# A language-model tower on one core: the mean of the embedding norm moved to ScalarE, the running maximum of x2 kept in 32 columns, and the maxima across partitions taken by TensorE transpositions and one VectorE pass

## The chip, the cores and the metric

The kernel runs on one NeuronCore of a Trainium2 chip. The metric is the device time of one launch in microseconds (us); lower is better. Engines are named as the profile names them: PE is TensorE's matmul side and PEld its weight load, DVE is VectorE, ACT is ScalarE, POOL is GpSimd and SP is SyncE. A name with a q behind it (POOLq) is the engine's instruction queue.

## The reference

Sixteen rows of 1024 tokens go through one layer of a small language model, 256 wide. In short form:

```python
h = norm(gene_emb[ids] + leaky(expression MLP) @ W2 + b2 + pos_emb) * gamma + beta      # embedding
x1 = layernorm(h)
v = x1 @ Wv.T                                             # over the 1024 positions of a row:
h = h + real(cumsum(v * rotors) * conj(rotors)) @ Wo.T    # rotors = exp(i * t * freqs)
x = act_qdq(layernorm(h))                                 # "x2": 16 bit, one scale for the whole tensor
up, gate = act_qdq(x @ q4(w_up).T), act_qdq(x @ q4(w_gate).T)     # 768 wide
gate = act_qdq(gate * u16(sigmoid(gate)))
o = act_qdq(gate * up)
return h + o @ q4(w_down).T
```

`act_qdq` divides by max(|x|)/32767 over the whole tensor, rounds and multiplies back. Each such scale needs the largest absolute value over all 16,384 tokens before its consumer may begin. `q4` rounds weights to 4 bits in blocks of 32.

## The kernel before

The tokens are cut into 32 chunks of 512 (`NC`, `CH`), each held as 4 tiles of 128 tokens (`TPC`) by 256 features. The work runs as stages, each a block with one hand-written instruction stream for each engine, ordered by semaphores. A block ends with all engines meeting, and the next begins after it.

- `prepare` (to about 87 us) builds tables and the rounded weights. DVE finds the largest weight of each partition and matrix (`wtop`, 128 x 3); POOL's `partition_all_reduce` (line 326) gives every partition the maximum over the 128 (`wall`), from which DVE makes powers of two.
- `attend` (about 87 to 652 us) makes the embedding, its norm, the attention-like scan, the second residual and x2. It is a software pipeline: at step n, the parts g, a, s, b, c, r, d, e of the code work on chunks n, n-1, ... n-7. In part s, DVE adds the gathered embedding (line 638, with the row sums in `ln_emb.total`), makes `ln_emb.mean` (line 674) and from it `centred` (line 683); ACT squares and takes the root (lines 499, 503). In part b, POOL adds beta (line 480), ACT squares the result with `ln_attn.mean` and takes the root, DVE inverts it (line 623, `ln_attn_inv`). In part c, DVE scans (line 633); in part r, POOL multiplies by the sine (`back_im`, line 471) and adds (`read`, line 476), DVE multiplies by the cosine (`back_re`, line 716). In part e, DVE reduces x2t to `chunk_max` (128 x 1, line 662) and folds it into column 0 of `w.largest` (line 689).
- `gate_up` (652 to 1166 us) loads x2t back, rounds it and multiplies with both weights; `gated_of_largest_gate` is a short block of 1-column operations that finds the largest possible gated value; `gated_max` is skipped by a branch with these inputs; `hidden` (1176 to 1531 us) makes the product of gate and up; `down` (1531 us to the end) multiplies it with w_down and adds the residual.
- Each of these four blocks begins with a `Scales` object. POOL's `partition_all_reduce` spreads the maximum of one or two columns of `w.largest` over all partitions (line 750; in `gated_of_largest_gate` a second one at line 936), then DVE makes scale, inverse and products from it in a chain of 1-column operations (lines 763 to 769), each waiting for the one before.

In `hidden`, POOL's `hd_sigq` (line 1126) rounds the sigmoid for each of the 96 units; its queue first runs `factors.reduce`. DVE there does three operations for each unit (lines 1144, 1136, 1156). In `down`, ACT rounds (line 1218), DVE splits into two halves (lines 1254, 1256), PE multiplies (lines 1241 to 1243).

Of the kernel before, what the change touches and what calls it, by code (L numbers as in the profile page):

```python
# [22 lines left out]
ACT = mybir.ActivationFunctionType  # L23
# [4 lines left out]
RMAX = bass.bass_isa.ReduceOp.max  # L28

P = 128  # L30
# [95 lines left out]

def prepare(nc, io, w, dram):
    with ExitStack() as ctx:
# [27 lines left out]
        wtop, wall, wpow, wfac = (sb(name, [P, 3], F32) for name in ("wtop", "wall", "wpow", "wfac"))  # L156
        whalf = [sb(f"whalf{m}", [P, 2, WW], F16) for m in range(3)]
# [14 lines left out]
        def _(dve):  # L172
# [74 lines left out]
            dve.wait_ge(wall_ready, 1)  # L247
            link(dve.tensor_scalar(wpow[:, :].bitcast(I32), wall[:, :].bitcast(I32), 0x7F800000, None,
# [55 lines left out]
        def _(pool):  # L304
# [56 lines left out]
        def _(pe):  # L361
# [5 lines left out]
            pe.wait_ge(ident_ready, 3)  # L367
            for m in range(3):
# [19 lines left out]
def attend(nc, io, w, dram):  # L388
    with ExitStack() as ctx:
# [28 lines left out]
        chunk_max = sb("chunk_max", [P, 1])  # L418
# [76 lines left out]
        def _(act):  # L495
# [20 lines left out]
            def step(g, a, s, b, c, r, d, e):  # L516
# [102 lines left out]
        def _(dve):  # L619
# [22 lines left out]
            def step(g, a, s, b, c, r, d, e):  # L642
# [90 lines left out]
class Scales:  # L733
# [6 lines left out]
    def __init__(self, w, name, sb, sem, column, width, real, scale, inv, products):  # L740
        self.largest = w.largest[:, column:column + width]
# [3 lines left out]
        self.every = sb(f"{name}_every", [P, width])[:, :]  # L745
        self.reduced, self.done = sem(f"{name}_reduced"), sem(f"{name}_factors")
        self.steps = 2 + (0 if real is None else 2) + len(products)

    def reduce(self, pool):
        pool.partition_all_reduce(self.every, self.largest, P, RMAX).then_inc(self.reduced, 1)  # L750

    def compute(self, dve):
# [8 lines left out]
        dve.wait_ge(self.reduced, 1)  # L761
# [26 lines left out]
def gate_up(nc, w, dram, xhi, xlo):  # L788
# [4 lines left out]
    with ExitStack() as ctx:  # L793
# [19 lines left out]
        factors = Scales(w, "sx", sb, sem, 0, 1, None, X_SCALE, X_INV,  # L813
# [3 lines left out]

        @block.gpsimd
        def _(pool):
            factors.reduce(pool)  # L820
# [35 lines left out]
        def _(pe):  # L856
# [9 lines left out]

            run_steps(pe, step, OFFSETS, UNROLL, FIRST, LAST)
# [41 lines left out]
def gated_of_largest_gate(nc, w):  # L909
# [8 lines left out]
    with ExitStack() as ctx:  # L918
# [6 lines left out]
        top, gate, real = sb("gt_top", [P, 1]), sb("gt_gate", [P, 1], I16), sb("gt_real", [P, 1])  # L925
        sig, sigq = sb("gt_sig", [P, 1]), sb("gt_sigq", [P, 1], U16)
        top_ready, gate_done = sem("gt_top_ready"), sem("gt_gate_done")
        sig_done, dve_step = sem("gt_sig_done"), sem("gt_step")
        f = w.factor
        factors = Scales(w, "sgu", sb, sem, 1, 2, G_REAL, G_SCALE, G_INV, [])  # L930
# [419 lines left out]
```

## Time and profile before

| | us |
|---|---|
| median of 3 runs (lowest to highest) | 1819.44 (1813.27 to 1820.43) |
| the profiled execution, its own time | 1820.55 |
| the profiled execution, span from first to last instruction | 1818.7 |
| mean granted TensorE clock | 0.968 |
| busy: PE, DVE, ACT, POOL | 1503.0, 1408.1, 1024.8, 528.2 |
| `attend`, roughly | 87 to 652 |
| `gate_up` | 652 to 1166 |
| the two blocks between | 1166 to 1176 |
| `hidden` | 1176 to 1531 |
| `down` | 1531 to 1819 |

The profile is of one execution; its times count from the first instruction. The busy shares are averages over stages that have different limits, so each stage is read by itself.

### The profile page before, as it was taken

To read this page: it belongs to the slowest core of one execution; us is meant where nothing else is said; L and a number is where in the kernel's file an instruction comes from. 1 tells how busy PE (TensorE), PEld (TensorE's weight loads), DVE (VectorE), ACT (ScalarE), POOL (GpSimd) and SP (SyncE) were. 2 spreads that over 40 slices of the span, in tenths; PEclk is the share of its full clock that TensorE was granted. 3 is DMA by queue.
4 is the path that set the end of the run, shared out by engine and by line. 5 is a ranking of instruction groups with operands and counts; after the bars stand their busy time and mean duration, and the time that the engine had idled before them with its cause. 6 is when DMAs were issued, how large, how long until landed. Compare 5 with 4: busy or idle time off the path is not lost. (4 is left out here: it accounts for less than half of the span.)

```text
span 1818.7 us, 26979 instructions
## 1 busy us (share of the span) xinstructions
PE 1503.0 (83%) x8174; PEld 900.6 (50%) x8174; DVE 1408.1 (77%) x2174; ACT 1024.8 (56%) x1877; POOL 528.2 (29%) x344
## 2 busy tenths in 40 slices
PE   0178888888888659999999999687877871999998
PEld 0146666666666424444444444233333330888887
DVE  6749999999999737777777777479999996445444
ACT  1357999888988522222222222189999994233332
POOL 4048878777877400000000000022222221000000
PEclk9989999999999879999999999899999996999999
DMA  3012323322222123333333333268888886788886
GB/s 119 2 50 67 106 101 106 106 94 101 95 103 99 70 93 132 134 137 129 138 138 138 138 138 127 98 219 300 300 301 302 300 302 245 259 324 316 306 315 245
DMA packets 107217, 308.92 MB, mean 170 GB/s; under 512 B 18848, under 2 KB 36775, under 8 KB 107047
## 3 DMA queue, kind: packets, MB, share of 16 engines
q1 hardware_dynamic: 84134, 274.85, 41.8%
q0 software_dynamic: 6144, 16.79, 3.2%
q10 hardware_dynamic: 16896, 16.78, 2.7%
q8 instruction: 19, 0.31, 0.1%
q14 instruction: 24, 0.19, 0.0%
HBM read 156.48 MB, written 151.88 MB: 170 GB/s over the span
## 5 line engine op out<-in xcount | busy, mean ns | idle before, releaser
L850 ACT ACTIVATE gu_up<-gu_ps 128x1024 f32<-128x1024 f32 x96 | 98.3, 1024 | 370.7 <-PE gu_ps L784 370.7
L782 PE MATMUL gu_ps<-xhi,ffn 128*128 (+1 forms) x768 | 291.7, 380 | 15.4 <-DVE xlo L890 15.4
L783 PE MATMUL gu_ps<-xlo,ffn 128*128 (+1 forms) x768 | 291.6, 380 | 0.0
L784 PE MATMUL gu_ps<-xhi,ffn 128*128 (+1 forms) x768 | 291.6, 380 | 0.0
L1241 PE MATMUL dn_ps<-ffn,dn_hi 128*128 128x256 f16 x768 | 210.9, 275 | 45.5 <-DVE dn_lo L1256 45.3
L782 PE MATMUL hd_ps<-xhi,ffn 128*128 (+1 forms) x384 | 147.4, 384 | 80.9 <-ACT hd_gate L1105 66.6
L1242 PE MATMUL dn_ps<-ffn,dn_hi 128*128 128x256 f16 x768 | 210.7, 274 | 0.0
L1243 PE MATMUL dn_ps<-ffn,dn_lo 128*128 128x256 f16 x768 | 210.6, 274 | 0.0
L1218 ACT ACTIVATE dn_int<-dn_prod,factor 128x3072 int16<-128x3072 f32 x32 | 91.3, 2855 | 191.8 <-DMA dn_prod<-prod_scratch 95.4
L1126 POOL TENSOR_SCALAR hd_sigq<-hd_sig 128x1024 uint16<-128x1024 f32 x96 | 101.1, 1053 | 245.6 <-DVE hd_gated L1144 216.1
L572 PE MATMUL ps_out<-wo,read 128*128 128x256 f32 x512 | 123.6, 396 | 39.3 <-POOL read L476 39.3
L488 POOL DMA_INDIRECT gene<-in_gene_emb,ids x128 | 144.9, 1132 | 37.0 <-issue 30.5
L750 POOL PARTITION_ALL_REDUCE sgu_every<-largest x1 | 0.4, 370 | 506.3 <-SPq L918 506.3
L783 PE MATMUL hd_ps<-xlo,ffn 128*128 (+1 forms) x384 | 146.5, 382 | 0.0
L784 PE MATMUL hd_ps<-xhi,ffn 128*128 (+1 forms) x384 | 146.5, 382 | 0.0
L572 PEld LDWEIGHTS ps_out<-wo,read 128*128 128x128 f32 x512 | 98.0, 196 | 77.6 <-POOL read L476 34.2
L1144 DVE SCALAR_TENSOR_TENSOR hd_gated<-hd_sigq,factor,hd_gate 128x1024 int16<-128x1024 uint16 x96 | 122.2, 1273 | 16.0 <-POOL hd_sigq L1126 16.0
L471 POOL TENSOR_TENSOR back_im<-memory,sin 128x1024 f32<-128x1024 f32 x32 | 108.2, 3383 | 83.6 <-DVE memory L633 83.6
L612 PE MATMUL ps_v<-x1t,wv 128*128 128x512 f32 x256 | 118.4, 605 | 14.8 <-ACT x1t L514 14.8
L876 DVE TENSOR_REDUCE gu_unit_max<-gu_ps 128x1 f32<-128x1024 f32 x96 | 117.5, 1224 | 16.6 <-PE gu_ps L784 9.2
L895 DVE TENSOR_REDUCE gu_unit_max<-gu_up 128x1 f32<-128x1024 f32 x64 | 78.1, 1220 | 66.7 <-ACT gu_up L850 66.7
L782 PEld LDWEIGHTS gu_ps<-xhi,ffn 128*128 128x128 f16 x768 | 75.3, 98 | 106.6 <-DVE xlo L890 15.8
(171 smaller groups left out, 3346.2 us busy)
## 6 DMA issues: line engine op xcount, KB each, us to landing
up_scratch<-gu_up SPq DMA_DIRECT2D x96, 512.0 KB, 2.6
hd_up<-up_scratch SPq DMA_DIRECT2D x96, 512.0 KB, 4.0
prod_scratch<-hd_prod SPq DMA_DIRECT2D x96, 512.0 KB, 2.9
dn_prod<-prod_scratch SPq DMA_DIRECT2D x32, 1536.0 KB, 8.6
h_scratch<-h SPq DMA_DIRECT2D x32, 512.0 KB, 2.6
x2t_scratch<-x2t SPq DMA_DIRECT2D x32, 512.0 KB, 2.7
gu_xin<-x2t_scratch SPq DMA_DIRECT2D x32, 512.0 KB, 4.0
dn_res<-h_scratch SPq DMA_DIRECT2D x32, 512.0 KB, 4.1
```

The source lines that it names most:

```text
L471: pool.tensor_tensor(back_im[:, :, :], memory[:, r.s2, 1, :, :], w.sin[:, :, CH * r.s2:CH * (r.s2 + 1)], ALU.mult).then_inc(im_done, 1)
L488: pool.indirect_dma_start(gene[:, a.s2, i, :], None, io["gene_emb"], bass.IndirectOffsetOnAxis(ap=ids[:, a.s2, i:i + 1], axis=0))\
L572: mm = pe.matmul(ps_out[:, i * H:(i + 1) * H], read[:, r.s2, h, i * P:(i + 1) * P], w.wo[:, h, :], start=(h == 0), stop=(h == KH - 1))
L612: mm = pe.matmul(ps_v[:, o * CH:(o + 1) * CH], w.wv[:, h, o * P:(o + 1) * P], x1t[:, h, :], start=(h == 0), stop=(h == KH - 1))
L782: pe.matmul(ps[:, i * CH:(i + 1) * CH], wa, hi, start=(h == 0), stop=False)
L783: pe.matmul(ps[:, i * CH:(i + 1) * CH], wa, lo, start=False, stop=False)
L784: mm = pe.matmul(ps[:, i * CH:(i + 1) * CH], wb, hi, start=False, stop=(h == KH - 1))
L876: dve.tensor_reduce(unit_max[:, 0, u:u + 1], ps[u][:, :], AX_X, ALU.max, apply_absolute_value=True).then_inc(gate_max, 1)
L1144: dve.scalar_tensor_tensor(out=gated[:, u, :], in0=sigq[:, u, :], scalar=w.factor[:, A_INV:A_INV + 1], in1=gate[:, u, :], op0=ALU.mult, op ...
L1241: pe.matmul(dst, hi, wa, start=(k == 0), stop=False)
L1242: pe.matmul(dst, hi, wb, start=False, stop=False)
L1243: mm = pe.matmul(dst, lo, wa, start=False, stop=(k == KI - 1))
```

## The change

Four things are done.

1. The mean of the embedding norm leaves DVE. ACT makes it with one activation (Copy, scale -1/H, 128 x 4), just before it squares the same chunk.
2. `chunk_max` has 32 columns. DVE writes the maximum of each chunk to its own column, and reduces the 32 columns into `w.largest[:, 0]` once, in the last step. The fold in every step, and the two waits around it, go.
3. All six `partition_all_reduce` instructions go. In their place PE transposes each column, broadcast to 128 x 128 by a zero step, into PSUM, so that every partition holds all 128 values; DVE reduces them along the free axis. In `gated_of_largest_gate` the two reductions become one of three columns. In `prepare` the weights' three columns are done the same way.
4. In `hidden` and the other blocks, the transpositions stand at the head of PE's queue, and nothing of the scales is left in POOL's. The identity tile `w.ident` is kept for the whole kernel.

```diff
+def spread_columns(pe, ps, columns, width, ident):
+    for i in range(width):
+        mm = pe.transpose(ps[:, i * P:(i + 1) * P], columns[:, i:i + 1].to_broadcast([P, P]), ident[:, :])
+    return mm
...
# prepare
             dve.wait_ge(wall_ready, 1)
+            link(dve.tensor_reduce(wall[:, :], psW[:, :].rearrange("p (m q) -> p m q", q=P), AX_X, ALU.max))
...
-            pool.wait_ge(dve_step, mark["wtop"])
-            pool.partition_all_reduce(wall[:, :], wtop[:, :], P, RMAX).then_inc(wall_ready, 1)
...
             pe.wait_ge(ident_ready, 3)
+            pe.wait_ge(dve_step, mark["wtop"])
+            spread_columns(pe, psW, wtop, 3, w.ident).then_inc(wall_ready, 1)
...
# attend
-        chunk_max = sb("chunk_max", [P, 1])
+        chunk_max = sb("chunk_max", [P, NC])
...
                 if s:
                     act.wait_ge(ln_emb.total_done, TPC * (s.c + 1))
+                    wait(act, centred_done, TPC * s.c)
+                    act.activation(ln_emb.mean[:, :], ln_emb.total[:, :], ACT.Copy, scale=-1.0 / H)\
+                       .then_inc(ln_emb.mean_done, 1)
                     squared(ln_emb, s, 1, emb, ln_emb.total, H, 0)
...
                 if e:
-                    wait(dve, largest_done, e.c)
                     dve.wait_ge(x2t_done, KH * (e.c + 1))
-                    dve.tensor_reduce(chunk_max[:, :], x2t[:, e.s2, :, :].rearrange("p h t -> p (h t)"), AX_X, ALU.max,
+                    dve.tensor_reduce(chunk_max[:, bass.ds(e.c, 1)], x2t[:, e.s2, :, :].rearrange("p h t -> p (h t)"), AX_X, ALU.max,
...
-                if s:
-                    dve.wait_ge(ln_emb.total_done, TPC * (s.c + 1))
-                    dve.tensor_scalar(ln_emb.mean[:, :], ln_emb.total[:, :], -1.0 / H, None, ALU.mult)\
-                       .then_inc(ln_emb.mean_done, 1)
...
-                if e:
-                    dve.wait_ge(max_done, e.c + 1)
-                    dve.tensor_tensor(w.largest[:, 0:1], w.largest[:, 0:1], chunk_max[:, :], ALU.max)\
-                       .then_inc(largest_done, 1)
+                if e and not d:
+                    dve.wait_ge(max_done, NC)
+                    dve.tensor_reduce(w.largest[:, 0:1], chunk_max[:, :], AX_X, ALU.max).then_inc(largest_done, 1)
...
# Scales
-    def reduce(self, pool):
-        pool.partition_all_reduce(self.every, self.largest, P, RMAX).then_inc(self.reduced, 1)
+    def reduce(self, pe):
+        spread_columns(pe, self.ps, self.largest, self.width, self.ident).then_inc(self.spread, 1)
...
-        dve.wait_ge(self.reduced, 1)
+        dve.wait_ge(self.spread, 1)
+        link(dve.tensor_reduce(self.all[:, :], self.ps[:, 0:self.width * P].rearrange("p (w q) -> p w q", q=P),
+                               AX_X, ALU.max))
...
# gate_up and down: on PE, before its steps; hidden the same, where POOL had it
-        @block.gpsimd
-        def _(pool):
-            factors.reduce(pool)
...
+            factors.reduce(pe)
             run_steps(pe, step, OFFSETS, UNROLL, FIRST, LAST)
...
# gated_of_largest_gate
-        @block.gpsimd
-        def _(pool):
-            factors.reduce(pool)
-            pool.partition_all_reduce(top[:, :], w.largest[:, 3:4], P, RMAX).then_inc(top_ready, 1)
+        @block.tensor
+        def _(pe):
+            factors.reduce(pe)
...
-            act.wait_ge(top_ready, 1)
             factors.ready(act)
...
# hidden, POOL's queue
-            factors.reduce(pool)
             run_steps(pool, step, OFFSETS, UNROLL, FIRST, LAST)
```

## Rows read from the trace of the kernel before

**Rows 1.** Stage `hidden`: us, then PE, PEld, DVE, ACT, POOL busy (x count), PEclk, DMA share, GB/s
```profile
1193.00:1531.00 338.00, 250.35 (x1088) 101.12 (x1086) 335.66 (x289) 304.44 (x279) 100.08 (x95) 0.97 0.85 292
```

**Rows 2.** Timeline of DVE, 400 to 420 us: start, us, engine, line, tiles [idle before <-releaser]
```profile
401.03 0.18 DVE L623 RECIPROCAL ln_attn_inv<-ln_attn_sd 128x4 f32<-128x4 f32 x1 [0.44 <-ACT ln_attn_sd L503]
...
413.64 0.91 DVE L674 TENSOR_SCALAR ln_emb_mean<-ln_emb_total 128x4 f32<-128x4 f32 x1
...
416.43 0.12 DVE L689 TENSOR_TENSOR largest<-largest,chunk_max 128x1 f32<-128x1 f32 x1
416.99 0.18 DVE L623 RECIPROCAL ln_attn_inv<-ln_attn_sd 128x4 f32<-128x4 f32 x1 [0.44 <-ACT ln_attn_sd L503]
```

**Rows 3.** Timeline of ACT, 400 to 420 us
```profile
414.55 0.51 ACT L499 ACTIVATE squares<-h,ln_attn_mean 128x256 bf16<-128x256 f32 x1 [0.47 <-POOL h L480]
...
416.66 0.30 ACT L503 ACTIVATE ln_attn_sd<-ln_attn_square,eps 128x4 f32<-128x4 f32 x1
```

**Rows 4.** Timeline of POOL, 400 to 420 us
```profile
406.31 3.40 POOL L471 TENSOR_TENSOR back_im<-memory,sin 128x1024 f32<-128x1024 f32 x1 [1.89 <-DVE memory L633]
409.84 2.36 POOL L476 TENSOR_TENSOR read<-back_re,back_im 128x1024 f32<-128x1024 f32 x1
412.15 2.37 POOL L480 TENSOR_TENSOR h<-h,beta 128x1024 f32<-128x1024 f32 x1
```

**Rows 5.** Lines 750, 480, 1126 and 308: duration ns min/median/max, first and last start us
```profile
L750 POOLq MODIFY_POOL_CONFIG  x4: 11/11/11, 652.0 to 1531.5; - x4
...
L480 POOLq MODIFY_POOL_CONFIG  x2: 32/32/32, 101.2 to 101.2; - x2
...
L1126 POOLq MODIFY_POOL_CONFIG  x2: 11/11/11, 1184.3 to 1184.3; - x2
...
L308 POOLq MODIFY_POOL_CONFIG  x2: 11/11/11, 1.2 to 1.3; - x2
```

**Rows 6.** Timeline at the start of `gate_up`
```profile
659.72 0.38 POOL L750 PARTITION_ALL_REDUCE sx_every<-largest  x1 [27.07 <-issue]
...
660.90 2.19 ACT L843 ACTIVATE gu_xint<-gu_xin,factor 128x1024 int16<-128x1024 f32 x2 [12.28 <-DVE factor L769]
```

**Rows 7.** DMA issues, 651 to 652.1 us: the first load, issued at 651.78, KB, us to landing
```profile
gu_xin<-x2t_scratch SPq DMA_DIRECT2D x1, 512.0 KB, 4.4
```

**Rows 8.** Timeline at the start of `gated_of_largest_gate`
```profile
1166.42 0.37 POOL L750 PARTITION_ALL_REDUCE sgu_every<-largest  x1 [506.33 <-SPq L918]
```

**Rows 9.** Timeline at the start of `hidden`
```profile
1182.93 1.15 ACT L1109 ACTIVATE hd_sig<-hd_gate,factor 128x1024 f32<-128x1024 int16 x1
...
1191.78 1.04 POOL L1126 TENSOR_SCALAR hd_sigq<-hd_sig 128x1024 uint16<-128x1024 f32 x1 [14.90 <-issue]
```

**Rows 10.** Timeline at the start of `down`
```profile
1540.52 0.38 POOL L750 PARTITION_ALL_REDUCE so_every<-largest  x1 [16.89 <-issue]
...
1541.90 5.60 ACT L1218 ACTIVATE dn_int<-dn_prod,factor 128x3072 int16<-128x3072 f32 x2 [21.83 <-DVE factor L769]
```

**Rows 11.** DMA issues, 1530 to 1531.6 us: the first load, issued at 1531.26
```profile
dn_prod<-prod_scratch SPq DMA_DIRECT2D x1, 1536.0 KB, 6.4
```

**Rows 12.** Waits, 1548 us to the end: engine, line waited for, us, times, longest
```profile
PE dn_ps L1241 <- DVE dn_lo L1256: 45.3, 16, 37.7
```

**Rows 13.** Timeline: operations like the added ones (8 transpositions; a reduction of 144 columns)
```profile
403.40 1.04 PE L563 MATMUL bank<-ident,x 128*128 128x128 f32 x8
...
57.56 0.30 DVE L243 TENSOR_REDUCE wtop<-wmax 128x3 f32<-128x144 f32 x1
```

**Rows 14.** Timeline of the first 32 us, POOL and DVE
```profile
8.00 0.98 POOL L308 IOTA pos_int<- 128x1024 int32 x1 [6.79 <-issue]
...
19.54 12.14 DVE L204 TENSOR_SCALAR below<-expr 128x128 f32<-128x128 f32 x4
```

**Rows 15.** Waits, 100 to 650 us
```profile
DVE ln_attn_inv L623 <- ACT ln_attn_sd L503: 18.6, 31, 2.6
ACT squares L499 <- POOL h L480: 15.4, 27, 2.8
```

More of the change, by code:

```diff
@@ L733, with __init__ @@
 class Scales:
-    def __init__(self, w, name, sb, sem, column, width, real, scale, inv, products):
-        self.largest = w.largest[:, column:column + width]
+    def __init__(self, w, name, sb, sem, ps, column, width, real, scale, inv, products, extra=0):
+        self.largest, self.ident, self.ps = w.largest[:, column:column + width + extra], w.ident, ps
         self.real = None if real is None else w.factor[:, real:real + width]
@@ L744, in __init__ @@
         self.products = [(w.factor[:, dst:dst + 1], a, b) for dst, a, b in products]
-        self.every = sb(f"{name}_every", [P, width])[:, :]
-        self.reduced, self.done = sem(f"{name}_reduced"), sem(f"{name}_factors")
-        self.steps = 2 + (0 if real is None else 2) + len(products)
-    def reduce(self, pool):
-        pool.partition_all_reduce(self.every, self.largest, P, RMAX).then_inc(self.reduced, 1)
+        self.width, self.all = width + extra, sb(f"{name}_every", [P, width + extra])
+        self.every = self.all[:, 0:width]
+        self.spread, self.done = sem(f"{name}_spread"), sem(f"{name}_factors")
+        self.steps = 3 + (0 if real is None else 2) + len(products)
+    def reduce(self, pe):
+        spread_columns(pe, self.ps, self.largest, self.width, self.ident).then_inc(self.spread, 1)
     def compute(self, dve):
@@ L812, in gate_up @@
         f = w.factor
-        factors = Scales(w, "sx", sb, sem, 0, 1, None, X_SCALE, X_INV,
+        top = ctx.enter_context(nc.psum_tensor("gu_top", [P, P], F32))
+        factors = Scales(w, "sx", sb, sem, top, 0, 1, None, X_SCALE, X_INV,
                          [(G_REAL, f[:, X_SCALE:X_SCALE + 1], w.unscale[:, 0:1]),
@@ L923, in sb @@
             return ctx.enter_context(nc.sbuf_tensor(name, shape, dt))
-        top, gate, real = sb("gt_top", [P, 1]), sb("gt_gate", [P, 1], I16), sb("gt_real", [P, 1])
+        gate, real = sb("gt_gate", [P, 1], I16), sb("gt_real", [P, 1])
         sig, sigq = sb("gt_sig", [P, 1]), sb("gt_sigq", [P, 1], U16)
-        top_ready, gate_done = sem("gt_top_ready"), sem("gt_gate_done")
+        gate_done = sem("gt_gate_done")
         sig_done, dve_step = sem("gt_sig_done"), sem("gt_step")
         f = w.factor
-        factors = Scales(w, "sgu", sb, sem, 1, 2, G_REAL, G_SCALE, G_INV, [])
+        factors = Scales(w, "sgu", sb, sem, ctx.enter_context(nc.psum_tensor("gt_tops", [P, 3 * P], F32)), 1, 2,
+                         G_REAL, G_SCALE, G_INV, [], extra=1)
+        top = factors.all[:, 2:3]
         block = ctx.enter_context(nc.Block())
-        @block.gpsimd
-        def _(pool):
-            factors.reduce(pool)
-            pool.partition_all_reduce(top[:, :], w.largest[:, 3:4], P, RMAX).then_inc(top_ready, 1)
+        @block.tensor
+        def _(pe):
+            factors.reduce(pe)
         @block.scalar
         def _(act):
-            act.wait_ge(top_ready, 1)
             factors.ready(act)
-            act.activation(gate[:, :], top[:, :], ACT.Copy, scale=f[:, G_INV:G_INV + 1]).then_inc(gate_done, 1)
+            act.activation(gate[:, :], top, ACT.Copy, scale=f[:, G_INV:G_INV + 1]).then_inc(gate_done, 1)
             act.wait_ge(gate_done, 1)
@@ L1068, in hidden @@
         f = w.factor
-        factors = Scales(w, "sa", sb, sem, 4, 1, A_REAL, A_SCALE, A_INV,
+        top = ctx.enter_context(nc.psum_tensor("hd_top", [P, P], F32))
+        factors = Scales(w, "sa", sb, sem, top, 4, 1, A_REAL, A_SCALE, A_INV,
                          [(O_REAL, f[:, A_SCALE:A_SCALE + 1], f[:, U_SCALE:U_SCALE + 1])])
@@ L1094, in step @@
                         split_products(pe, ps[u], w.ffn[0], xhi, xlo, m.c, u).then_inc(mm_done, 1)
+            factors.reduce(pe)
             run_steps(pe, step, OFFSETS, UNROLL, FIRST, LAST)
@@ L1190, in down @@
         f = w.factor
-        factors = Scales(w, "so", sb, sem, 5, 1, O_REAL, O_SCALE, O_INV,
+        top = ctx.enter_context(nc.psum_tensor("dn_top", [P, P], F32))
+        factors = Scales(w, "so", sb, sem, top, 5, 1, O_REAL, O_SCALE, O_INV,
                          [(D_REAL, f[:, O_SCALE:O_SCALE + 1], w.unscale[:, 2:3])])
         block = ctx.enter_context(nc.Block())
-        @block.gpsimd
-        def _(pool):
-            factors.reduce(pool)
         @block.sync
@@ L1244, in step @@
                     mm.then_inc(mm_done, 1)
+            factors.reduce(pe)
             run_steps(pe, step, OFFSETS, UNROLL, FIRST, LAST)
```

4 lines of the change are left out of this document (2 added, 2 removed).

## Prediction, written before the changed kernel was run

> **What bounds the kernel now.** I read the stages one by one, since each has its own limit, and read for each the timeline of every engine in a stretch where the pattern repeats, then the starts of the stages, then the waits.
>
> In `attend` the period is 15.96 us: DVE's `ln_attn_inv` starts at 401.03 and again at 416.99 [rows 2]. DVE is nearly full, which makes it look like the bound, but the reader should see the 0.44 us for which it sits idle before that instruction, every step: 31 waits, 18.6 us [rows 2, 15]. What sets the period is a ring through three engines without a gap. When DVE's scans end, POOL makes `back_im` (406.31), `read` (409.84) and the beta addition (412.15, to 414.52) [rows 4]; ACT has been waiting 0.47 us for just that and squares from 414.55, its root ends at 416.96 [rows 3]; DVE inverts at 416.99 and scans again, and POOL's next `back_im` waits for the scans. Three POOL operations take 406.31 to 414.52 = 8.2 us, ACT 2.4 us, DVE's inverse and scans the rest. Work that DVE or ACT does outside this ring is free as long as it fits in the 0.44 and 0.47 us.
>
> In `hidden` DVE is the bound: 335.66 of 338 us [rows 1]. In `down` PE waits 45.3 us in all for DVE's split, 37.7 of it before its first matmul [rows 12], so once started it hardly stops (7.6 us in 15 waits). Both then end earlier by what they start earlier.
>
> Between stages the reader should look at POOL. A `MODIFY_POOL_CONFIG` stands wherever POOL passes from ordinary operations to `partition_all_reduce` or back, and behind it is a gap in which nothing runs. From 1.3 to the iota at 8.00: 6.7 us. From 652.0 to the reduction at 659.72: 7.7. From 1184.3 to `hd_sigq` at 1191.78: 7.5. From 1531.5 to 1540.52: 9.0 [rows 5, 6, 9, 10, 14]. The reduction itself takes 0.38 us. Where POOL did not change over, there is no such gap (1166.42, right as its block begins [rows 8]). So the price is not the reduction but changing over, twice for each round trip, once of it at a place that names no reduction: the first `hd_sigq`. (The Trainium skill, "GPSIMD Engine Reference", section 2.1, has the first call after a fresh load paying about 6 us, unseen in the profile. The gaps here are longer, 6.7 to 9.0, and the rows decide.)
>
> **The mean on ACT.** DVE loses an instruction of 0.91 us, 414.55 - 413.64. That is not its work: it is 128 x 4, and it ends 0.03 us after POOL's addition does (414.52) [rows 2, 4]. It waits for POOL. When it goes, the stall has to be asked for: next on DVE are `ln_ffn_shift` and `centred`. Either they inherit the stall or they run early and DVE waits 0.44 + up to 0.82 + 0.12 us for the root. Both give 0, because the ring does not pass here. (The Trainium skill, "SBUF — State Buffer", section "Who interferes with whom", lets a DVE instruction with two SBUF inputs also block against a POOL instruction that reads SBUF. By it the shift, with two such inputs, inherits the wait to 414.52 and DVE gets back nothing even where DVE is the bound: it takes most of rival 2's 26 us away. That the old wait ends with POOL's addition agrees with it for the instruction there, and no row of this steady state shows the shift against POOL.)
>
> ACT gets one 128 x 4 activation; the root, of the same shape, takes 0.30 us [rows 3]. It goes ahead of the squares of the embedding, whose queue behind it is these squares, a root, the hidden activation and then the wait of 0.47 us for POOL. So it is hidden by 0.17 us or more, and DVE, which needs the mean some 2 us later, isn't kept. If the cover were gone it would cost 0.30 us in some 28 steps, 8 us. In the first three steps the pipeline is filling and ACT is on the path: +0.3 x 3, I take +0.6 for the overlap. Bounds 0 and +8.
>
> **32 columns.** The fold takes 0.12 us at 416.43, ahead of DVE's idle 0.44 us [rows 2]: 0. The last reduction of 32 columns costs no more than that of 144 columns (0.30 us) [rows 13] and lies beside the last store of x2t, for which the block waits anyway: 0.
>
> **Price of the new way.** Eight 128 x 128 transpositions took 1.04 us, so 0.13 each at full clock [rows 13]; at stage starts the clock may be half, 0.26. The reduction of 144 columns took 0.30 us, one of 128 is the same, one of 3 x 128 I put at 0.30 + 0.25 = 0.55 (256 elements more, some 1 ns each). With hand-overs: one column 0.6 to 0.7 us, three columns 1.2 to 1.4. The old way, once its code is there, 0.38 + 0.03.
>
> **Stage by stage.**
>
> - `prepare`: the reduction was waited for from 57.9, and its change-over was done long before. PE is idle; its transpositions hide behind DVE's scale and reciprocal. DVE's chain gets one more operation: +0.57. Bounds 0 and +1.4.
> - `attend`: +0.6, as above. The change-over before the first beta addition (101.2 [rows 5]) goes too, but ACT comes to the squares behind it only after the second chunk's embedding, which waits for PE: 0.
> - `gate_up`: ACT starts at 660.90 [rows 6]. Without the 7.7 us it would start about 653.5, but its first load, issued at 651.78, lands 4.4 us later, at 656.2 [rows 7]. So what is late next is the load: 656.25 instead of 660.90, -4.65. PE is the bound behind it and takes it over. Bounds -4.65 and, if the new chain were slow by 3 us, -4.
> - `gated_of_largest_gate`: here POOL had its code. 0.41 us becomes about 1.3: +0.9, on the path of a block in which everything is a chain. Bounds +0.3 and +1.5. (The Trainium skill, "GPSIMD Engine Reference", section 4.1, names GpSimd for a reduction along the partitions. The 0.37 us here speaks for it, the 9.0 of `down` against.)
> - `hidden`: one transposition ahead of PE's products, +0.3 for the first gate. Its sigmoid ended at 1184.08, and POOL's rounding began at 1191.78 [rows 9]. The wait of 7.7 us goes: -7.7 + 0.3 = -7.4. DVE carries it to the end.
> - `down`: ACT starts at 1541.90 [rows 10]. The factors would be ready near 1533, but the first load, issued at 1531.26, lands 6.4 us later, at 1537.7 [rows 11]: -4.2. The loads of this stage run close to PE's pace, so I carry -4.1; bounds -3 and -4.3.
>
> Sum: 0.57 + 0.6 - 4.65 + 0.9 - 7.4 - 4.1 = -14.1 us. The profiled execution goes from a span of 1818.7 (its own time 1820.55) to 1804.6 (1806.5). It was 1.1 us above the median of the three runs, 1819.44, which gives 1805.3 us, 0.8% less. By the 6 us of the Trainium skill's "GPSIMD Engine Reference", section 2.1, in place of 7.7 in `hidden`, the sum would be -12.4; the two stages limited by their loads would not change.
>
> About 0.5% (9 us) is what a measurement of this kernel can tell from no change: its three runs lie 7 us apart.
>
> **Rivals.**
>
> 1. *The first change-over goes too.* The launch ends with POOL on the reduction's code, and the iota at its start then waits 6.7 us [rows 14]. If POOL keeps its code between launches, a kernel without reductions finds it in place. DVE, whose first instruction waits for the iota, would then start 6.7 us earlier and get through its comparisons before POOL's long additions begin at 12.9 us. Four of them took 12.14 us [rows 14], stuck behind POOL. I estimate the prologue 10 us shorter: 1795. For it: the gap is of the kind that a change-over makes. Against: the instruction before the iota stands in the program, and nothing shows that it is ever skipped. 14%.
> 2. *DVE is the bound of `attend` after all*, and 0.82 + 0.12 us each in some 28 steps come back: -26 more, 1779. Against it stand 31 waits of DVE for ACT [rows 15]. 3%.
> 3. *The change-over in `hidden` stays*, because `hd_sigq` is another operation than any before it and its code is loaded for itself. Then -14.1 + 7.4 = -6.7: 1812.7, no change that can be told. Against: iota, selection, addition and cast all followed the one gap at 8.00. 8%. With it the case that a gain is lost again in `down`, whose transfers run near their limit: 1810 or so, 6%; half of that within the bound of 0.5%.
> 4. *Slower: ACT becomes the ring's longest side.* The mean with its two waits uses up the 0.47 us [rows 3, 15]. Each 0.1 us beyond costs 2.8 us over 28 steps (27 waits and some more [rows 15]); to undo 14.1 us the insertion has to cost 0.47 + 0.5 = 0.97 us, and 1.3 us for slower by over 0.5%. The nearest row, the root, is 0.30. An insertion of 0.6 to 0.9 gives 1809 to 1817. For it: the squares are what the whole ring passes through. 5% for slower, 4% for the part between.
>
> My forecast has 60%. Its own range, from the bounds of the terms and the 7 us spread of the runs, is 1800 to 1810. The range that leaves out 2 in 10 reaches to rival 1 and to rival 3: 1793 to 1813. Faster by over 0.5%: the forecast, rivals 1 and 2 and half of the loss in `down`, 0.80. Within 0.5%: 0.15. Slower: 0.05.
>
> **What the profile would show.** No `MODIFY_POOL_CONFIG` behind the start; ACT's first `gu_xint` about 4.4 us behind the issue of the first load and `dn_int` about 6.4; the first `hd_sigq` right behind the first `hd_sig`; the period of `attend` still 15.96 us, with POOL's three operations unchanged and DVE idle longer or the shift stretched; the block at 1166 longer by about 1 us. I am wrong if ACT waits less than 0.1 us for POOL's addition, if the period moves, or if a gap of 6 us and more still stands before an ordinary POOL operation behind the iota.

## The result, and the profile after

The changed kernel takes 1791.49 us (median of 4 runs, 1789.60 to 1795.94), the kernel before in its 4 runs 1816.36 us (1812.97 to 1820.43). The ratio is 0.9866, 95% interval 0.9842 to 0.989: about 1.3% faster. The prediction, 1805.3 us with a range from 1793 to 1813, had the direction right and the size wrong; the median lies 1.5 us below the range.

The profiled execution took 1792.32 us, with a span of 1790.5 us (before 1818.7) and a mean granted clock of 0.970. PE was busy for 1501.1 us, DVE 1396.5, ACT 1027.1, POOL 532.4, so next to nothing was saved in work but for DVE's 11.6 us (1408.1 before). Of these, 9.6 lie in `attend` (492.6 to 483.0) and 2.8 in the start up to `wtop` (43.3 to 40.6); the busy time of an instruction includes the time for which it is held up. What moved is where the engines stand.

**The start.** Timeline of POOL and DVE in the first 48 us of the changed kernel (start, us, engine, line, tiles, and in brackets the idle time before and what ended it):

```profile
1.25 0.98 POOL L316 IOTA pos_int<- 128x1024 int32 x1
...
13.51 4.51 POOL L324 TENSOR_TENSOR place<-place,b 128x2048 f32<-128x2048 f32 x1 [10.09 <-DMA place<-in_pos]
...
6.89 1.01 DVE L211 TENSOR_SCALAR below<-expr 128x128 f32<-128x128 f32 x4
...
20.28 4.03 DVE L233 CAST gpart<-grow 9x256 bf16<-9x256 f32 x1
...
48.04 0.30 DVE L250 TENSOR_REDUCE wtop<-wmax 128x3 f32<-128x144 f32 x1
```

The iota starts at 1.25 where it started at 8.00 [rows 14]. DVE's four comparisons come 12.65 us earlier, ahead of POOL's long addition at 13.51, and take 1.01 us where they took 12.14 [rows 14]. When they are done, DVE is 23.8 us ahead of the kernel before (8.00 instead of 31.78). It does not keep that lead: the small operations that follow now stand beside POOL's additions. Five casts and subtractions of `grow` take 14.3 us where they took 1.7, and the multiplications behind them 8.6 where they took 6.9. One of the five is the cast of 4.03 us shown above; in the kernel before it took 0.28:

```profile
40.55 0.28 DVE L226 CAST gpart<-grow 9x256 bf16<-9x256 f32 x1
```

`wtop` is there at 48.04 instead of 57.56 [rows 13]: 9.5 us that no term of the prediction's sum contains. The instruction that the prediction argued from is still in POOL's queue. What stands at the iota's line, by the changed kernel's trace (duration in ns, first and last start):

```profile
L316 POOLq MODIFY_POOL_CONFIG  x2: 20/20/20, 1.2 to 1.2; - x2
```

Before, 6.7 us in which nothing ran followed the same pair [rows 5, 14]; here the iota follows it at once.

**`attend`.** Timelines of DVE, POOL and ACT in one step of the changed kernel:

```profile
390.75 0.18 DVE L634 RECIPROCAL ln_attn_inv<-ln_attn_sd 128x4 f32<-128x4 f32 x1 [0.74 <-ACT ln_attn_sd L511]
...
403.49 0.78 DVE L638 SCALAR_TENSOR_TENSOR ln_ffn_shift<-ln_ffn_total,ln_ffn_inv 128x4 f32<-128x4 f32 x1
...
406.73 0.18 DVE L634 RECIPROCAL ln_attn_inv<-ln_attn_sd 128x4 f32<-128x4 f32 x1 [0.74 <-ACT ln_attn_sd L511]
```

```profile
396.05 3.40 POOL L479 TENSOR_TENSOR back_im<-memory,sin 128x1024 f32<-128x1024 f32 x1 [1.83 <-DVE memory L644]
399.58 2.36 POOL L484 TENSOR_TENSOR read<-back_re,back_im 128x1024 f32<-128x1024 f32 x1
401.89 2.37 POOL L488 TENSOR_TENSOR h<-h,beta 128x1024 f32<-128x1024 f32 x1
```

```profile
404.29 0.51 ACT L507 ACTIVATE squares<-h,ln_attn_mean 128x256 bf16<-128x256 f32 x1 [0.37 <-POOL h L488]
...
406.40 0.30 ACT L511 ACTIVATE ln_attn_sd<-ln_attn_square,eps 128x4 f32<-128x4 f32 x1
```

This step takes 406.73 - 390.75 = 15.98 us, one of before 15.96 [rows 2]. POOL's three operations are the same as before [rows 4] and ACT still waits for their end, now 0.37 us instead of 0.47 [rows 3]: the new activation cost ACT 0.10. DVE's idle time before `ln_attn_inv` grew from 0.44 to 0.74 us. Most of the stall that the old mean carried (0.91 us) has gone on to the next instruction, and the rest is the longer idle time. `ln_ffn_shift`, 128 x 4, takes 0.78 us from 403.49 to 404.27, and POOL's addition ends at 404.26. By the Trainium skill, "SBUF — State Buffer", section "Who interferes with whom", a DVE instruction with two SBUF inputs blocks against a POOL instruction that reads SBUF; this row agrees.

**The starts of the stages.** Timeline of the changed kernel at the start of `gate_up`, in `gated_of_largest_gate`, and at the start of `hidden` and `down`:

```profile
641.98 5.20 SPq L832 DMA_DIRECT2D gu_xin<-x2t_scratch  x3
642.49 0.29 DVE L768 TENSOR_REDUCE sx_every<-gu_top 128x1 f32<-128x128 f32 x1 [2.79 <-PE gu_top L129]
...
645.68 2.36 ACT L848 ACTIVATE gu_xint<-gu_xin,factor 128x1024 int16<-128x1024 f32 x2 [7.44 <-DMA gu_xin<-x2t_scratch]
...
1151.89 0.88 PE L129 MATMUL gt_tops<-ident,largest 128*128 128x128 f32 x3 [4.21 <-PEq L801]
1152.80 0.56 DVE L768 TENSOR_REDUCE sgu_every<-gt_tops 128x3 f32<-128x384 f32 x1 [2.36 <-PE gt_tops L129]
...
1162.49 0.45 PE L129 MATMUL hd_top<-ident,largest 128*128 128x128 f32 x1 [9.72 <-PEq L971]
...
1169.18 1.15 ACT L1117 ACTIVATE hd_sig<-hd_gate,factor 128x1024 f32<-128x1024 int16 x1
...
1170.53 1.05 POOL L1134 TENSOR_SCALAR hd_sigq<-hd_sig 128x1024 uint16<-128x1024 f32 x1 [548.30 <-ACT hd_sig L1117]
...
1510.22 0.94 SPq L1208 DMA_DIRECT2D dn_prod<-prod_scratch  x2
...
1517.24 2.85 ACT L1222 ACTIVATE dn_int<-dn_prod,factor 128x3072 int16<-128x3072 f32 x1 [17.01 <-DMA dn_prod<-prod_scratch]
```

In `gate_up` and `down` ACT waits for its load now, not for the factor as before [rows 6, 10]: 645.68 - 641.98 = 3.7 us after the issue, and 1517.24 - 1510.22 = 7.0. In `hidden` the rounding follows the end of the sigmoid (1170.33) by 0.2 us where 7.7 us lay between them [rows 9]. Every idle stretch of several microseconds that is left ahead of a POOL operation ends on data of another engine or a load.

**Where the stages are full.** Windows of `hidden`, the columns as in [rows 1], and the waits of PE from 1505 us to the end (us in total, times, longest):

```profile
1172.00:1508.00 336.00, 256.97 (x1122) 104.53 (x1120) 334.99 (x288) 309.13 (x285) 99.46 (x95) 0.98 0.85 294
```

```profile
PE dn_ps L1245 <- DVE dn_lo L1261: 18.0, 16, 12.3
```

DVE is busy for 334.99 of 336 us, so `hidden` is bound as before [rows 1]. In `down` 18.0 us of waiting stand where 45.3 stood [rows 12]. The two first waits count from different points: before, PE was idle since the end of `hidden`, now since its transposition of the maximum.

The account, each term a difference between the two traces from one marker to the next, beside the forecast:

| stretch | forecast | measured |
|---|---|---|
| start to `wtop` | 0 | -9.5 |
| `wtop` to the first instruction of `attend` | +0.6 | +0.3 |
| `attend`, to the first load of x2t | +0.6 | -0.6 |
| `gate_up`, to its first matmul | -4.65 | -5.4 |
| `gate_up`, rest | 0 | +0.7 |
| `gated_of_largest_gate` (1150.28 to 1156.70, before 1164.80 to 1170.20) | +0.9 | +1.0 |
| from there to the first load of `hidden` | 0 | -0.5 |
| `hidden`, to the first `hd_gated` | -7.4 | -7.2 |
| `hidden`, rest | 0 | +0.2 |
| `down`, to the first `dn_int` | -4.1 | -3.6 |
| `down`, rest | 0 | -3.6 |
| sum | -14.1 | -28.2 |

The last row, `down`, rest, is not the change's. From the start of the first `dn_int` to that of the last `dn_res`, the three traces of kernels whose `down` waits for POOL's reduction took 268.8, 270.6 and 272.1 us, the ten of kernels where it waits for PE's transposition 268.3 to 273.5 (all thirteen traces of this document); this pair happens to be one of the longest and one of the shortest. `attend` as a whole took 561.0 to 565.7 us in seven traces, of kernels with its old or its new code, so its -0.6 cannot be told from nothing either. The medians are 24.9 us apart, the spans of the two traces 28.2.

### The profile page after: what moved, and what is told of

Read it like the earlier page. It is cut to its first block and busy times, and to the rows that moved or that the text cites. A ratio compares the mean times of both kernels' runs of the same rounds, so it can differ in the third digit from the quotient of the medians.

```text
span 1790.5 us, 26953 instructions
## 1 busy us (share of the span) xinstructions
PE 1501.1 (84%) x8183; PEld 899.9 (50%) x8183; DVE 1396.5 (78%) x2116; ACT 1027.1 (57%) x1909; POOL 532.4 (30%) x338
## 5 line engine op out<-in xcount | busy, mean ns | idle before, releaser
L496 POOL DMA_INDIRECT gene<-in_gene_emb,ids x128 | 151.6, 1185 | 36.9 <-issue 30.6
L1259 DVE CAST dn_hi<-dn_int 128x3072 f16<-128x3072 int16 x32 | 30.7, 960 | 128.8 <-ACT dn_int L1222 128.8
```

Of the source, the lines that this page charges most:

```text
L496: pool.indirect_dma_start(gene[:, a.s2, i, :], None, io["gene_emb"], bass.IndirectOffsetOnAxis(ap=ids[:, a.s2, i:i + 1], axis=0))\
```

## Experiments: whose code POOL holds when a launch begins

Theory: each change-over of POOL's code costs 7 to 9 us wherever it occurs, and the code stays between launches, so that the last POOL instruction of a launch settles whether the next one waits at its iota. Rival: the iota is fast for a reason inside the launch, because no reduction stands in the program, or because DVE's and PE's new parts of `prepare` start it differently.

**The reduction put back where nobody needs it.** One unused `partition_all_reduce` on POOL in `down`:

```diff
+        @block.gpsimd
+        def _(pool):
+            pool.partition_all_reduce(last_code[:, 0:1], w.largest[:, 5:6], P, bass.bass_isa.ReduceOp.max)\
+                .then_inc(last_done, 1)
```

> The changed kernel with one partition_all_reduce more, at the start of down on POOL, whose result nobody reads. Theory A (POOL keeps between launches the code that the last launch left): each launch ends on the reduction's code, so the iota starts near 8 us again instead of 1.25, DVE finds its weight maxima (wtop) near 57.5 us instead of 48.0, and the kernel takes about 9.5 us more than the changed one, 1801 us. Theory B (the gap at the start of the old kernel is owed to something else, such as where the engines begin): the iota starts at 1.25 us and the time is that of the changed kernel, 1791.5.

**The same, with an ordinary addition of one column behind it.**

```diff
+            pool.wait_ge(last_done, 1)
+            pool.tensor_tensor(last_code[:, 1:2], w.largest[:, 5:6], w.largest[:, 5:6], ALU.add).then_inc(last_done, 1)
```

> As ends_on_reduction, with one ordinary addition of one column behind the reduction on POOL, which DVE, ACT and PE do not wait for. Theory A: the launch ends on the ordinary code, so the iota starts at 1.25 us and the time is that of the changed kernel, 1791.5 us, though the program holds a reduction. Theory C (a program that holds any reduction pays at its start, whatever it ends on): the iota starts near 8 us and the time is about 1801.

**The kernel before, with only that addition behind its last reduction.**

```diff
 # down, POOL's queue
             factors.reduce(pool)
+            pool.wait_ge(factors.reduced, 1)
+            pool.tensor_tensor(last_code[:, 1:2], w.largest[:, 5:6], w.largest[:, 5:6], ALU.add).then_inc(last_done, 1)
```

> The kernel before, all six reductions kept, with one ordinary addition of one column at the end of POOL's queue in down. Theory A: the gap ahead of the iota goes and with it 9 to 9.5 us: 0.5% faster than the kernel before, about 1807 us, with the gaps at gate_up, hidden and down as before. Theories B and C: the time of the kernel before, 1816.

Measured, on one chip, with the kernel before at 1815.23 us there:

| kernel | us | ratio to before (95%) | iota starts | `wtop` |
|---|---|---|---|---|
| the change + reduction at the end | 1803.23 | 0.9937 (0.9917 to 0.9956) | 7.99 | 56.52 |
| the change + reduction + addition | 1793.25 | 0.9872 (0.985 to 0.9894) | 1.50 | 47.93 |
| before + addition at the end | 1803.29 | 0.9937 (0.9916 to 0.9958) | 1.50 | 46.53 |

Timelines of the start and of the end of POOL's queue, first with the reduction last:

```profile
7.99 0.98 POOL L316 IOTA pos_int<- 128x1024 int32 x1 [6.78 <-issue]
...
13.65 12.46 DVE L211 TENSOR_SCALAR below<-expr 128x128 f32<-128x128 f32 x4
...
1523.32 0.38 POOL L1206 PARTITION_ALL_REDUCE last_code<-largest  x1 [16.18 <-issue]
```

then with the addition behind it:

```profile
1.50 0.99 POOL L316 IOTA pos_int<- 128x1024 int32 x1 [0.29 <-POOL ident_b L315]
...
7.16 1.01 DVE L211 TENSOR_SCALAR below<-expr 128x128 f32<-128x128 f32 x4
...
1518.14 0.38 POOL L1206 PARTITION_ALL_REDUCE last_code<-largest  x1 [15.56 <-issue]
1526.40 0.58 POOL L1209 TENSOR_TENSOR last_code<-largest 128x1 f32<-128x1 f32 x1 [7.88 <-issue]
```

and the kernel before with its addition:

```profile
1.50 0.99 POOL L308 IOTA pos_int<- 128x1024 int32 x1 [0.29 <-POOL ident_b L307]
...
1525.26 0.38 POOL L750 PARTITION_ALL_REDUCE so_every<-largest  x1 [16.74 <-issue]
1532.44 0.84 POOL L1200 TENSOR_TENSOR last_code<-largest 128x1 f32<-128x1 f32 x1 [6.80 <-issue]
```

What decides is the kind of the last POOL instruction of the launch. All thirteen traces agree: the iota starts at 7.99, 8.00 and 8.68 us in the three kernels whose POOL ends on a reduction, and between 1.25 and 1.50 us in the ten that end on an ordinary operation. A reduction that nobody waits for, 273 us ahead of the end, brings the 6.78 us back to the next launch's first microseconds; an addition of one column behind it takes them away again, since POOL then changes back while `down` runs on other engines (7.88 and 6.80 us in which nobody waits). Between the first two kernels lie 10.0 us, of which 8.6 stand at `wtop`. The third kernel shows that the edit needs nothing of the change: one instruction makes the kernel before 0.6% faster. The rival falls, since neither the absence of reductions nor the new `prepare` is in the third kernel. It gained 11.9 us by the medians where 9 to 9.5 were expected, and 11.0 at `wtop`: the iota is 6.5 us earlier there as well, and the rest depends on which of DVE's small operations come to stand beside POOL's additions. No trace spans two launches, so that it is the code that carries over is inferred from the first microseconds of the next one; that the last instruction decides is measured.

**The edits of `attend` alone.** The kernel before with the mean on ACT and the 32 columns, and with its reductions as they were:

```diff
+                    act.activation(ln_emb.mean[:, :], ln_emb.total[:, :], ACT.Copy, scale=-1.0 / H)\
+                       .then_inc(ln_emb.mean_done, 1)
...
+                if e and not d:
+                    dve.tensor_reduce(w.largest[:, 0:1], chunk_max[:, :], AX_X, ALU.max).then_inc(largest_done, 1)
```

> The kernel before with only the mean on ACT and the 32 columns. My theory (a ring POOL, ACT, DVE sets the period of attend): the period stays 15.96 us, the stall of the old mean shows up in the shift, DVE idles up to 0.3 us longer ahead of ln_attn_inv; attend within 1 us of before (it takes 564.8 us from the memset of row_parts to the first load of gate_up), ratio 1.000. Rival (DVE is the bound): 0.9 us less in some 28 steps, 25 us, ratio 0.986. Rival (ACT is the longest side): slower by up to 8 us.

It took 1816.86 us (12 runs) against 1815.23 (17 runs), ratio 1.0008 (0.9996 to 1.002): no change. The waits say why. From 100 to 640 us in this kernel:

```profile
DVE ln_attn_inv L626 <- ACT ln_attn_sd L503: 27.5, 31, 2.6
ACT squares L499 <- POOL h L480: 13.3, 27, 2.8
```

DVE waits 27.5 us where it waited 18.6 and ACT 13.3 where it waited 15.4 [rows 15]: what left DVE's queue for good became idle time, 0.3 us a step; the rest went into the shift, which takes 0.78 us here too (at 412.06 us).

**The reduction of `hidden` back on POOL,** the rest as changed:

```diff
 # hidden
-            factors.reduce(pe)
...
+            pool.partition_all_reduce(factors.every, factors.largest, P, bass.bass_isa.ReduceOp.max)\
+                .then_inc(factors.spread, 1)
             run_steps(pool, step, OFFSETS, UNROLL, FIRST, LAST)
```

> The changed kernel with only the reduction of hidden given back to POOL, at the head of its queue. If each change-over costs 7.5 to 9 us where it stands and can hide only in what POOL waits for anyway: the reduction comes some 8 us after the block begins (its factors aren't needed before the first hd_gated), and then the first hd_sigq comes another 7.5 us behind the later of the reduction and the first hd_sig. So the first hd_gated starts 15 to 17 us behind the block's first load instead of 9.3, and the kernel takes 6 to 9 us more than the changed one, 1798 to 1800; the iota still starts at 1.3 us. If the code of hd_sigq had to be loaded for itself in any case, it would cost 0.

It took 1800.49 us, ratio to before 0.9905 (0.9882 to 0.9928), the change itself 0.9866: 7 us slower than the change by the ratios, 9 by the medians. Timeline at the start of `hidden`:

```profile
1167.42 0.38 POOL L1139 PARTITION_ALL_REDUCE sa_every<-largest  x1 [546.69 <-issue]
...
1176.05 1.04 POOL L1136 TENSOR_SCALAR hd_sigq<-hd_sig 128x1024 uint16<-128x1024 f32 x1 [8.25 <-issue]
1177.20 1.28 DVE L1155 SCALAR_TENSOR_TENSOR hd_gated<-hd_sigq,factor,hd_gate 128x1024 int16<-128x1024 uint16 x1 [8.44 <-POOL hd_sigq L1136]
```

Both change-overs of one round trip stand here: the first load is issued at 1160.99, POOL reduces 6.4 us later, and behind the reduction 8.25 us pass before an operation that was not touched. The first `hd_gated` comes 16.2 us after the first load, with the change 9.25, so 7.0 us are the price of one reduction at this place. That is the term -7.4 of the prediction, measured by itself. The terms of `gate_up` and `down` were not isolated so; they rest on the rows of the two traces. The iota of this launch started at 1.50, since `hd_sigq` ran last on POOL.

## Experiments: what sets the step of `attend`

The prediction held that a ring through DVE's scans, POOL's three operations and ACT's squares sets the step, and that DVE has room. I tested it by shortening POOL's part.

**POOL's beta addition left out.** This kernel does not add beta, so its output lacks it.

```diff
-                    pool.tensor_tensor(h0[:, b.s4, :, :], h0[:, b.s4, :, :],
-                                       w.beta[:, :].unsqueeze(1).to_broadcast([P, TPC, H]), ALU.add)\
-                        .then_inc(h0_done, 1)
+                    pool.sem_inc(h0_done, 1)
```

> The changed kernel with POOL's addition of beta left out (the embedding lacks beta). It takes 2.37 us out of the ring POOL, ACT, DVE. If that ring sets the period of attend (15.98 us), the period falls to what the next ring allows: read, PE, DVE's products and scans, back_im, over two steps, which I work out as 31.9 minus DVE's idle 0.74 and its stalled 0.62 us, halved: 15.3 us. attend becomes some 19 us shorter. If DVE were the bound, nothing but the stall of the shift would go.

A single run took 1785.61 us, 6 us below the change: most of the expected gain of 19 us did not come. The instructions of `back_im`, first of the kernel before, then of the change and then of this kernel (duration in ns, first and last start in us):

```profile
L471 POOL TENSOR_TENSOR back_im<-memory,sin x32: 3302/3394/3403, 136.6 to 626.8; 128x1024 f32<-128x1024 f32 x32
```

```profile
L479 POOL TENSOR_TENSOR back_im<-memory,sin x32: 3301/3396/3408, 126.2 to 616.4; 128x1024 f32<-128x1024 f32 x32
```

```profile
L479 POOL TENSOR_TENSOR back_im<-memory,sin x32: 3297/3396/3406, 126.4 to 609.5; 128x1024 f32<-128x1024 f32 x32
```

Over 31 steps the mean step is 490.2/31 = 15.81 us before and with the change, and 483.1/31 = 15.58 here (steps alternate a little, so that a single one may show 15.98). Waits of this kernel, 120 to 560 us:

```profile
DVE ln_attn_inv L632 <- ACT ln_attn_sd L509: 24.3, 28, 1.0
...
ACT x1t L520 <- PE bank L606: 34.7, 56, 4.7
```

DVE still waits for ACT in every step, and ACT no longer waits for POOL but, in the steady state, for PE. That only POOL's ring has to be shortened is refuted by this run. I read from these waits that ACT's own sequence, with the copies of x1t that wait for PE, is a second ring, 0.23 us below POOL's; no run shortens that ring alone beneath a shortened POOL.

**One or two of the four tiles of h0 made whole by DVE, behind `back_re`;** POOL adds beta to the others:

```diff
+                if s:
+                    for i in range(3, TPC):
+                        dve.scalar_tensor_tensor(out=h0[:, s.s4, i, :], in0=centred[:, i, :],
+                                                 scalar=ln_emb.inv[:, i:i + 1], in1=w.beta[:, :],
+                                                 op0=ALU.mult, op1=ALU.add).then_inc(ln_emb.out_done, 1)
```

> The changed kernel where DVE makes one of the four tiles of the embedding (centred times inverse plus beta, one operation of 0.4 us behind back_re), and ACT and POOL the other three. Ring theory: POOL's addition is 0.6 us shorter, the period falls from 15.98 to about 15.4 us, attend by 16 us, and the kernel takes about 1776. DVE-bound theory: DVE has 0.4 us more to do in each step, slower by 12 us.

> As beta_tiles_on_dve_1 with two tiles. POOL's addition is 1.2 us shorter, which puts the ring at 14.8 us, below DVE's own 14.6 + 0.8 = 15.4 us; the period is then DVE's, about 15.45 us: attend 15 us shorter than in the changed kernel, about the same as with one tile. DVE-bound theory: slower by 24 us.

Both were slower: 1842.63 us with one tile (ratio 1.0145, 1.0127 to 1.0163) and 1919.53 with two (1.0564, 1.0547 to 1.058). Timeline with one tile, POOL and DVE:

```profile
407.84 3.38 POOL L479 TENSOR_TENSOR back_im<-memory,sin 128x1024 f32<-128x1024 f32 x1 [5.27 <-DVE memory L644]
...
408.94 2.58 DVE L725 SCALAR_TENSOR_TENSOR h<-centred,ln_emb_inv,beta 128x256 f32<-128x256 f32 x1
```

and with two tiles on DVE, the row that groups both:

```profile
407.44 5.05 DVE L725 SCALAR_TENSOR_TENSOR h<-centred,ln_emb_inv,beta 128x256 f32<-128x256 f32 x2
```

The instruction reads two SBUF tensors, and where it stands POOL multiplies. It ends at 411.52, 0.3 us after `back_im` (411.22): work of some 0.4 us takes 2.58. A second tile ends at 412.49, 0.3 us after `read`. The mean step, from the same instructions of `back_im`, is 17.50 us with one tile and 19.93 with two. Nothing in DVE's load says so; both theories of the expectation had counted only the work, and both missed.

**The same tile in DVE's idle time.** It now stands between the inverse of the embedding norm and `ln_attn_inv`, where POOL only issues gathers:

```diff
+                    dve.wait_ge(centred_done, TPC * (s.c + 1))
+                    dve.wait_ge(ln_emb.inv_done, s.c + 1)
+                    dve.scalar_tensor_tensor(out=h0[:, s.s4, 3, :], in0=centred[:, 3, :],
+                                             scalar=ln_emb.inv[:, 3:4], in1=w.beta[:, :],
+                                             op0=ALU.mult, op1=ALU.add).then_inc(ln_emb.out_done, 1)
```

> The changed kernel, but the fourth of the four tiles of h0 (embedding norm) is made whole by DVE, scale and beta in one instruction, right behind the inverse of the embedding norm; ACT makes three tiles and POOL adds beta to three. In the earlier variant this DVE tile took 2.58 us because it stood while POOL read two tensors from SBUF; here it stands in the 0.74 us that DVE is idle ahead of ln_attn_inv, while POOL computes nothing. If the stay of that tile was POOL's doing, it takes 0.4 to 0.5 us here. The ring of attend (15.98 us a step) holds POOL's addition of 2.37 us; a quarter less, 0.59 us, makes 15.4 us a step, so 27 steps give 16 us less: about 1776 us. If ACT's own sequence bounds the step only 0.05 to 0.3 us below POOL's ring, ACT too has one tile (0.3 to 0.4 us) less, so the gain stands. Rival: DVE is the bound once its idle of 0.74 us is filled (0.74 - 0.45 leaves 0.29 us), which would give 15.7 us a step and some 8 us.

**ACT's order alone:** two tiles of h0 ahead of the copies of x1t, where ACT waits for PE.

```diff
+                    wait(act, ln_ffn.total_done, TPC * (s.c - 3))
+                    for i in range(2):
+                        act.activation(h0[:, s.s4, i, :], centred[:, i, :], ACT.Copy, scale=ln_emb.inv[:, i:i + 1])\
+                           .then_inc(ln_emb.out_done, 1)
...
-                    for i in range(TPC):
+                    for i in range(2, TPC):
```

> The changed kernel, but ACT makes h0 tiles 0 and 1 ahead of its copies of x1t, into the 0.76 us that it waits there for PE. Theory that POOL's ring (read, beta addition, squares, root, inverse, back_im) sets the step of 15.98 us: the addition waits for read, not for ACT's tiles, so nothing changes: 1791 us, within 4. Rival that ACT's queue sets the step: up to 0.76 us a step less, 10 to 20 us.

**Both moves.**

> The changed kernel with both edits: DVE makes one tile of h0 in its idle time, POOL adds beta to three, and ACT makes two of its tiles ahead of the copies of x1t. If POOL's ring alone sets the step once its addition is a quarter shorter, this is the same as with DVE's tile alone (about 15.4 us a step, 1776 us). If ACT's own sequence then is the bound, this one is faster than DVE's tile alone by up to 0.3 us a step, 8 us.

Measured, with the kernel before at 1817.11 us on that chip: the tile in the idle time 1780.24 (0.9794, 0.977 to 0.9817), ACT's order alone 1792.36 (0.9858, 0.9831 to 0.9886), both 1778.90 (0.9798, 0.9773 to 0.9822). The order gives nothing that can be told, with or without the tile. The tile gives 12 us. Timeline of it, DVE and POOL, and its instructions of `back_im`:

```profile
397.02 0.21 DVE L638 SCALAR_TENSOR_TENSOR ln_ffn_shift<-ln_ffn_total,ln_ffn_inv 128x4 f32<-128x4 f32 x1
...
399.06 0.48 DVE L695 SCALAR_TENSOR_TENSOR h<-centred,ln_emb_inv,beta 128x256 f32<-128x256 f32 x1
399.46 0.18 DVE L634 RECIPROCAL ln_attn_inv<-ln_attn_sd 128x4 f32<-128x4 f32 x1
```

```profile
395.08 1.82 POOL L488 TENSOR_TENSOR h<-h,beta 128x768 f32<-128x768 f32 x1
...
398.34 0.95 POOL L496 DMA_INDIRECT gene<-in_gene_emb,ids  x1 [0.30 <-issue]
```

```profile
L479 POOL TENSOR_TENSOR back_im<-memory,sin x32: 3294/3396/3403, 125.5 to 604.7; 128x1024 f32<-128x1024 f32 x32
```

The same instruction takes 0.48 us here and 2.58 beside `back_im`: the stay was POOL's doing. POOL's addition is over at 396.90, so the shift at 397.02 no longer stalls (0.21 us, with the change 0.78). The mean step is 479.2/31 = 15.46 us, 0.35 less than the change's, and 31 steps of it are 11 us. Expected were 15.4 against 15.98, so the expectation had the place and the sign, and its gain was 4 us too large; a gain of 0.35 us a step lies nearer the rival's 0.3 than its own 0.6. The waits, 120 to 560 us, say why this tile gives what leaving the addition out did not:

```profile
DVE spun L678 <- PE ps_v L623: 9.6, 24, 1.6
DVE ln_attn_inv L634 <- ACT ln_attn_sd L511: 0.9, 2, 0.7
```

ACT has one tile less and POOL a quarter less, and now DVE waits hardly any more: 10.5 us of 440. DVE is the next bound, as the rival of this run had it. Its time is the lowest of all kernels here but for the one with both moves, from which it cannot be told apart; both are 2% below the kernel before.

## Why the prediction was wrong, step by step

- **The step that failed** is the one that weighed rival 1: "the instruction before the iota stands in the program, and nothing shows that it is ever skipped". The sum has no term for the 6.7 us at the iota, so it priced the start at 0, and rival 1 got 14%. The instruction did stay; whether a wait stands behind it is settled by what POOL ran last in the launch before. That was measured with the reduction at the end (7.99, 56.52) and with the addition (1.50, 47.93). The sign of it was in the rows used: behind the same `MODIFY_POOL_CONFIG` stood gaps of 6.7, 7.7, 7.5 and 9.0 us [rows 5, 6, 9, 10, 14], the prediction itself called the price that of changing over, and the kernel before ends with POOL on a reduction [rows 10]. The gap at the iota is then the second half of that round trip.
- **Its size.** Rival 1 said 10 us for the start, by POOL's 6.7 us and DVE's comparisons getting ahead of POOL's additions. 9.5 were measured, and the comparisons did get ahead (12.14 us became 1.01). But that the two sizes agree is partly luck: when the comparisons were done DVE was 23.8 us ahead, and it then lost 14.3 us of this lead in later operations, most of it beside POOL's additions. Rival 1 had neither figure. The forecast's -14.1 with this 9.5 is -23.6, beside 24.9 between the medians. Of the 13.8 us between the forecast 1805.3 and the measured 1791.5, the missing term is 9.5 and another 3.1 come from the kernel before, whose median moved from 1819.44 to 1816.36 with its fourth run.
- **`prepare`**: +0.57 forecast, +0.3 measured up to `attend`; the reduction of three columns takes 0.56 us, as estimated.
- **`attend`**: no gain from DVE held, and rival 2 fell, by the run of these edits alone (ratio 1.0008). Which of its two outcomes would come, the prediction left open: the stall moved to `ln_ffn_shift`, and DVE waits 0.30 us longer. The +0.6 for the filling of the pipeline is not borne out and not refuted: `back_im` first ran 47.0 to 49.5 us after the first instruction of `attend` in seven traces, and the longest is that of the kernel before. ACT's activation costs 0.10 us of its wait, so rival 4 had less under it than feared. What bounds the step 0.23 us below POOL's ring, by the waits ACT's own sequence, the prediction did not see; it had no bearing on the result, but on what a next edit can gain.
- **`gate_up`**: the load as the next thing late was right. It landed in 3.7 us instead of 4.4, hence -5.4 for -4.65; 0.7 us were given back by the end of the stage.
- **`gated_of_largest_gate`**: +0.9 forecast, +1.0 measured.
- **`hidden`**: -7.4 forecast, -7.2 measured, and 7.0 by the reduction put back there. Rival 3, that the gap ahead of the rounding stays, fell.
- **`down`**: -4.1 forecast, -3.6 measured; the load landed in 7.0 us instead of 6.4. The further 3.6 us of the stage are within what its length varies by between executions, and no term of the prediction stands for them.

## What to carry to other kernels

Where POOL passes from one kind of instruction to another, look for an idle stretch (here 6.7 to 9.0 us) behind `MODIFY_POOL_CONFIG`, count both halves of the round trip, and count the launch as a circle: the last POOL instruction sets what the first one waits for. A cheap ordinary POOL instruction at the end, where nobody waits, repaired the start; a few transpositions and a VectorE reduction, 0.45 and 0.29 us for one column, did away with the round trips in the middle. Before moving work into an engine's idle time, look at what the other engines do in that stretch: the same VectorE instruction took 0.48 us beside a POOL that only issued gathers and 2.58 beside a multiplying one.

## What the runs showed of the hardware that was not expected

- What POOL ran last in a launch decides how the next one starts, as if its code outlived the launch. With a reduction last, the next launch's iota starts at 7.99 us; with an ordinary operation last, at 1.50. (The Trainium skill, "GPSIMD Engine Reference", section 2.1, tells of about 6 us at the first call of freshly loaded code, which the profile does not show as an instruction. The trace agrees in kind; its gaps are 6.7 to 9.0 us, and they stand ahead of the iota, the rounding and a one-column addition as well as ahead of the reduction.)
- Fills did not ask for it: in the kernel before, three fills of POOL run between 0.73 and 1.21 us, behind a launch that had ended on a reduction, and only the iota behind them waits.
- 6.7 us of POOL at the start became 9.5 at `wtop`. VectorE had gained 17 us more when its comparisons, ahead of POOL's additions, were done, and lost 14.3 again, 12.7 of them in casts and subtractions of 9 x 256 that then stood beside the additions (4.03 us for a cast that had taken 0.28).
- A 128 x 4 activation took 0.19 us, and ACT's next instruction started 0.09 to 0.10 us after its start.
